# Own attention of a perceiver layer: weighted sums with seven heads' values moving instead of one

**Profile.** How to read it: one execution, slowest core, us unless ns; L and a number is a source line. 1 busy time by engine, 2 the same in 40 slices (tenths; PEclk the granted TensorE clock), 3 DMA queues, 4 the chain that set the end, 5 groups by cost and what they waited for, 6 DMA issues and landing times.

```text
span 356.6 us, 9180 instructions
## 1 busy us (share of the span) xinstructions
PE 326.9 (92%) x3631; PEld 170.0 (48%) x3631; DVE 199.3 (56%) x507; ACT 225.6 (63%) x344; POOL 8.3 (2%) x25
## 2 busy tenths in 40 slices
PE   7989999749999999999998799988999999999994
PEld 7445554424333333333343768973544444444432
DVE  7899999893432243224334767178654355344423
ACT  3679999996999999999999267042122222212211
POOL 3500000000000000000000000000000000000000
PEclk9999999978999999999999999699999999999999
DMA  7711210000000000000000899999799998983210
GB/s 249 259 61 61 65 54 0 2 0 2 2 3 3 2 0 2 2 2 2 2 2 2 317 356 384 347 373 334 220 378 369 363 340 272 374 271 119 62 62 31
DMA packets 19080, 51.23 MB, mean 144 GB/s; under 512 B 1457, under 2 KB 5729, under 8 KB 19041
## 3 DMA queue, kind: packets, MB, share of 16 engines
q1 hardware_dynamic: 14624, 37.71, 31.2%
q10 hardware_dynamic: 4416, 12.98, 10.3%
HBM read 68.26 MB, written 0.26 MB: 192 GB/s over the span
## 4 chain that ended last, share of the span: by engine, by line
PE 42%; ACT 32%; DVE 20%; issue 2%; DMA 2%; SPq 1%; ACTq 0%; DVEq 0%
ACT arena L1034 29%; PE proj L821 10%; PE scores L863 4%; PE scores L885 4%; PE scores L772 3%; DVE arena L1197 3%; DVE arena L1205 3%; PE scores L869 2%; PE scores L836 2%; DVE rs_h L1185 2%; DMA arena<-ctxT_dram 2%; DVE rs_y L1191 2%; PE proj L594 2%; DVE arena L1221 2%; DVE arena L1202 1%
## 5 line engine op out<-in xcount | busy, mean ns | idle before, releaser
L1034 ACT ACTIVATE arena<-scores 128x2048 f32<-128x2048 f32 x85 | 115.5, 1535 | 3.6 <-PE scores L576 3.5
L594 PE MATMUL proj<-arena 128*32 128x256 f32 x1024 | 73.8, 392 | 0.6 <-ACT arena L1034 0.6
L576 PE MATMUL scores<-arena 64*128 64x256 f16 x512 | 43.2, 276 | 10.5 <-ACT arena L1034 8.8
L500 PE MATMUL proj<-arena 128*128 128x512 f16 x192 | 45.7, 379 | 0.0
L1318 DVE TENSOR_SCALAR arena<-proj 128x256 f32 (+1 forms) x16 | 6.8, 424 | 64.7 <-PE proj L594 64.7
L576 PEld LDWEIGHTS scores<-arena 64*128 64x128 f16 x512 | 18.3, 95 | 46.8 <-ACT arena L1034 27.5
L821 PE MATMUL proj<-arena 128*32 128x352 f32 x448 | 38.9, 465 | 0.0
L594 PEld LDWEIGHTS proj<-arena 128*32 128x32 f32 x1024 | 24.9, 110 | 26.9 <-issue 18.4
L1430 DVE COPY arena<-scores 128x256 f32<-128x256 f32 x32 | 13.6, 425 | 30.2 <-PE scores L838 30.2
L968 ACT ACTIVATE arena<-scores 128x1024 f16 (+1 forms) x28 | 29.5, 1062 | 0.4 <-PE scores L520 0.4
L1095 ACT ACTIVATE arena<-scores 128x256 f16<-128x256 f32 x28 | 9.2, 381 | 26.9 <-PE scores L869 26.9
(11 more groups left out here) (226 smaller groups left out, 442.0 us busy)
## 6 DMA issues: line engine op xcount, KB each, us to landing
arena<-moe_w_dram SPq DMA_DIRECT2D x48, 480.0 KB
arena<-moe_w_dram SPq DMA_DIRECT2D x10, 1920.0 KB, 16.4
arena<-moe_w_dram ACTq DMA_DIRECT2D x6, 1920.0 KB, 10.8
arena<-ctxT_dram SPq DMA_DIRECT2D x8, 512.0 KB, 4.4
arena<-moe_w_dram SPq DMA_DIRECT2D x48, 48.0 KB
arena<-moe_w_dram SPq DMA_DIRECT2D x10, 192.0 KB, 17.0
arena<-moe_w_dram ACTq DMA_DIRECT2D x6, 192.0 KB, 13.0
arena<-shared_w_dram SPq DMA_DIRECT2D x1, 960.0 KB
```

The source lines that it names most:

```text
L500: last = nc.tensor.matmul(pj[c % 2][:, :], ctx_hl[:, slot, ch, at:at + P], wkv_hl[:, wh, kt, :], start=(kt == 0 and n == 0), stop=(kt == K ...
L576: last = nc.tensor.matmul(sc[s % 2][:, at:at + 256], k_stage[rows, n % 2, c * P:(c + 1) * P], q_stage[rows, n % 2, 0:256], start=True, sto ...
L594: last = nc.tensor.matmul(pj[n % 2][32 * j:32 * j + 32, 0:2 * P], v_stage[:, n % 2, (4 * cp + 2 * half + two) * 2 * VW:(4 * cp + 2 * half ...
L1034: nc.scalar.activation(probs[s % 4], sc[s % 2][:, 0:pairs * 1024], ACT.Exp, scale=XD ** -0.5 / QK_UP ** 2).then_inc(probs_ready, 1)
```

**Old kernel.**

- time, median of 3 runs: 359.59 us (358.92 to 360.03)
- the profiled execution's own time; its span: 358.34 us; 356.6 us
- busy: PE, ScalarE, VectorE: 92%, 63%, 56% of the span
- mean granted TensorE clock over the span: 0.98
- granted clock, 76 to 82 us, and 82 to 84 us: 0.50, and 0.79
- granted clock, 222 to 223, 223 to 228, 228 to 230 us: 0.90, 0.50, 0.60
- granted clock in the stretches read on either side of these two: 1.00
- PE busy in 72 to 78 us, ahead of and into the first fall: 1.85 us of 6
- own attention, from its first scores to the last weighted sum: 206.1 to 226.3 us

**Reference program.**

```python
# x [2,128,256]: two batches of 128 tokens. Three stages, each with a layernorm and a residual:
x = x + cross_attention(layernorm(x), ctx_2048)      # 32 heads of 8, 2048 context rows
x = x + own_attention(layernorm(x))                  # this change
x = x + experts(layernorm(x))                        # 64 experts, 6 of them per token, and a shared one

def own_attention(x):                                # H = 16 heads, dh = 16, S = 128
    qkv = (x @ W_qkv + b_qkv).reshape(B, S, H, 3 * dh).transpose(0, 2, 1, 3)
    q, k, v = split(qkv, 3, axis=-1)
    weights = softmax(einsum('bhqd,bhkd->bhqk', q / sqrt(dh), k), axis=-1)
    attn = einsum('bhqk,bhkd->bhqd', weights, v)     # the weighted sums
    return attn.transpose(0, 2, 1, 3).reshape(B, S, E) @ W_out + b_out
```

**Change tried.** A weighted sum now takes as its moving operand the values of its own head and of the six heads behind it (fewer where heads run out, counted over both batches: 4, 3, 2 and 1 heads in the last unit), up to 119 columns. Only the first 17 of the columns that it writes are wanted. The sums of a batch lie 17 columns apart instead of 32, so that the next heads' sums overwrite the surplus; the normalization reads them at the new distance. The idle products ahead of the last unit's weighted sums are two instead of three.

```diff
+SV_WIDE = 7
...
+            sv_flat = sv[:, :, :, :].rearrange("p b h d -> p (b h d)")
+
             def self_weigh(u):
 
                 b, s = u // SQ, u % SQ
                 pe.wait_ge(pT_ready, u + 1)
                 for j in range(4):
-                    at = (4 * s + j) * 32
-                    last = nc.tensor.matmul((turn_bank, av)[b][:, at:at + SVW], sprobT[:, u % 2, j * P:(j + 1) * P],
-                                            sv[:, b, 4 * s + j, :], start=True, stop=True, skip_group_check=True)
+
+                    head = b * SH + 4 * s + j
+                    wide = min(SV_WIDE, B * SH - head) * SVW
+                    at = (4 * s + j) * SVW
+                    last = nc.tensor.matmul((turn_bank, av)[b][:, at:at + wide], sprobT[:, u % 2, j * P:(j + 1) * P],
+                                            sv_flat[:, head * SVW:head * SVW + wide], start=True, stop=True,
+                                            skip_group_check=True)
                 last.then_inc(o_ready, 1)
...
                 if u == units - 1:
-                    keep_warm(3, sc[0])
+                    keep_warm(2, sc[0])
...
             def self_norm(b):
 
                 dve.wait_ge(o_ready, SQ * (b + 1))
-                got = (turn_bank, av)[b][:, :].rearrange("p (h d) -> p h d", d=32)
+                got = (turn_bank, av)[b][:, 0:SH * SVW].rearrange("p (h d) -> p h d", d=SVW)
```

**Predicted.** The prediction took TensorE at half clock to bound the stretch from 220.4 to 232.0 us. Five pieces of 6.94 us would shrink to 3.9, 3.0 us less, all on the path: 356.6 us, range 355.7 to 359.2.

**Outcome.** New time over old: 0.9877, so faster.

| | before | after |
|---|---|---|
| time, median (range) | 359.69 us (358.92 to 360.03, 4 runs) | 355.05 us (354.63 to 355.98, 4 runs) |
| ratio, 95% interval | | 0.9877 (0.9852 to 0.9903) |
| the profiled execution's own time; its span | 358.34 us; 356.6 us | 355.98 us; 354.2 us |
| mean granted clock of the profiled execution | 0.98 | 0.987 |
| granted clock, 222 to 230 us | 0.90 falling to 0.50, back to 1.00 near 229.6 us | 1.00 |

The two profiled executions differ by only 2.36 us, so a part of the answer has to be looked for in how executions of one kernel differ.

What follows compares the result with a forecast made beforehand.

Steps and rivals of the forecast that it cites:

- TensorE bounds the stretch: From 220.4 to 232.0 us the chain of waits runs through TensorE almost without a gap, at half clock about 222.8 to 229.6.
- the gain is the clock's: In the five pieces from 223.34 us, added columns keep the clock up; all the gain, 3.0 us, comes from that.
- the wide products are free at full clock: In the weighted sums, 119 columns instead of 17 cost next to nothing: 0.122 us a 128-column product against 0.120.
- the stages behind keep the gain: All 3.0 us are on the path: behind come 2 us of projection, routing and experts, where the chain goes by TensorE.
- the price of the time at half clock: Five pieces from 223.34 us, 6.94 us in all, shrink to 3.9 us together: 3.0 us less.
- the clock falls anyway: The last two units are narrower, so the clock still falls: time near 359.3 us; within 0.3% was given 0.14.
- it falls later: The fall moves into projection and first feed-forward products, costing its 3 us and more: 360.8 us; slower was given 0.07.

**Why the gain was there, and larger than forecast.**

**The main cause.** The kernel went from 359.69 to 355.05 us because the wide products keep TensorE's clock at its upper level through the end of own attention. In three traces with narrow products and nothing in their place, two of the kernel before and one of the changed kernel with the width alone taken back to 17 columns, the granted clock is 0.50 for 6.8, 10.2 and 10.2 us from 220 to 223 us on; in the three others it is 1.00 there. Taking only the width back undid all of the gain (359.66 us, where the kernel before took 359.51 beside it and the changed one 355.05). Keeping the width at 17 and adding one idle 128-column product in each of seven units brought it back but for 0.8 us (355.88 us). So the wide products hold the clock, and idle products beside narrow ones do so too; the closer distance of the sums and the missing idle product do not (the width was taken back with both of them in place, and the idle product put back cost 0.23 us by the traces). The kernel before fits this: of its 35 executions in the experiments, two had a mean clock of 0.987 and 0.990 instead of 0.969 to 0.980, and they took 354.96 and 355.25 us, the time of the changed kernel. Neither of the two was traced.

**That TensorE bounds the stretch, and that the gain is the clock's: right.** In the kernel before, the records call TensorE busy for 17.53 of the 18 us around the fall, and yet its products there take about twice their time: eight records of the last unit 1.52 us on the chain against 0.80 in the changed kernel, eight of the idle products 1.89 against 0.99. From the idle products ahead of the last unit to the residual sum the chain went from 8.7 to 5.6 us.

**That the wide products are free at full clock: right.** Eight loads of the 128x128 weights take 0.97 us in either kernel, and the columns fit beside them: 0.96 us for eight records of 17 columns, 1.05 us for eight of 119. From the start of unit 1's sums to that of unit 5's the chain grew from 7.04 to 7.12 us.

**That the stages behind keep the gain: right as far as the experts.** From the residual sum to the first product of the shared expert it takes 13.09 us before and 13.08 after.

**The size: wrong, and this is the step that failed.** The forecast was 356.6 us, with 355.7 as the lower end of its range; the kernel took 355.05. The forecast had one term, the price of the time at half clock, read from a single execution. There the fall lasted 6.8 us, and the term came to 3.0 us; the range left 0.9 us for more. Against that execution the term was good: own attention went from 31.04 to 27.86 us, 3.18 us. But the fall is not always that long. In another trace of the unchanged kernel it lasted 10.2 us and also slowed unit 6 and the projection: own attention takes 32.69 us there, 4.83 us more than in the changed kernel. With the width alone taken back the fall lasted 10.2 us as well, and own attention takes 32.44 us, 4.58 us more. So the term was 3.2 us in one trace and 4.6 and 4.8 in two others.

The stages begin and end at these pieces of the chain of waits: the turn of h ahead of own attention, the residual sum behind it, and the first product of the shared expert. Here they are for the first trace before, and then for the change:

```profile
201.01 0.67 PE scores L478 x4
232.05 0.70 DVE xres L1418
245.14 1.89 PE scores L772 x8
```

```profile
200.35 0.67 PE scores L479 x4
228.21 0.70 DVE xres L1425
241.29 1.89 PE scores L779 x8
```

The stages of four executions, in us:

| execution | ahead of it | own attention | to the first shared product | experts, end | span |
|---|---|---|---|---|---|
| before, first trace (358.34 us) | 201.01 | 31.04 | 13.09 | 111.46 | 356.6 |
| before, second trace (360.48 us) | 200.30 | 32.69 | 13.09 | 112.62 | 358.7 |
| the change (355.98 us) | 200.35 | 27.86 | 13.08 | 112.91 | 354.2 |
| width taken back (358.48 us) | 199.47 | 32.44 | 13.10 | 111.69 | 356.7 |

Between the second trace and the change, own attention gives 4.83 us and the rest takes 0.33 back: 4.5 us in all, near the 4.64 us between the medians. That is a comparison of two single executions. The stages that the change does not touch differ by up to 1.5 us from one of the four to the next, and the first trace has the shortest expert stage but also the longest way to own attention. So that the fall can be longer than the forecast took it for is shown; that the longer one is the usual one is an inference from two of three traces and from the medians.

The profiled execution's own time gave no sure warning. It was 358.34 us, less than each of the three timed ones (358.92 to 360.03), and it had the short fall; but with the width taken back the profiled execution was the fastest of ten as well (358.48 us), and it had the long one.

The Trainium skill (TensorE: Matmul & The Clock Gate, section "What's actually happening") says that at a kernel's start the number of products that run at the lower clock varies from run to run. These traces show the like in the middle of a kernel: 6.8 and 10.2 us at 0.50 in two executions of one kernel. The Trainium skill (same page, section "HAM oscillation — how this bites in real kernels") puts falls of the clock down to gaps in which TensorE idles. The fall in own attention does not bear that out: the longest idle time of TensorE between 216 and 223 us in the first trace is 0.47 us.

**The forecast's two ways to fail: neither came.** One was that the clock falls anyway, as the last units are narrower because heads run out (68 to 17 columns in the last); it held through them. The other was that it falls later, where it would cost as much. It did not: it is 1.00 in the changed kernel in every window read from 218 to 350 us, and lower again only in the last 4 us of the span.

**What moved in the experts has another cause.** The changed kernel's profiled execution lost 1.45 us of its gain there against the first trace before. For 1.09 us of it, TensorE waited once for the queue that issues the loads of the late experts' weights. The lines of its timeline: the issue that held the queue up and the last one, and TensorE's product behind it, with the idle time before it in brackets.

```profile
335.80 1.54 SPq L399 DMA_DIRECT2D arena<-moe_w_dram  x1
...
341.46 0.07 SPq L399 DMA_DIRECT2D arena<-moe_w_dram  x1
341.60 1.39 PE L828 MATMUL proj<-arena 128*32 128x352 f32 x16 [1.09 <-DVE bv_sb L1432]
```

An issue that took 0.35 us in the first trace before took 1.54; the last issue ended at 341.53 and the product started 0.07 us behind it (the view blames VectorE, whose write had ended 0.8 us before). The second trace of the kernel before has the same:

```profile
340.24 1.61 SPq L398 DMA_DIRECT2D arena<-moe_w_dram  x1
...
345.95 0.07 SPq L398 DMA_DIRECT2D arena<-moe_w_dram  x1
346.10 1.39 PE L821 MATMUL proj<-arena 128*32 128x352 f32 x16 [0.93 <-DVE bv_sb L1425]
```

It does not need the change, as it is in one of the two traces before. It is in both traces with wide products too, and not in that with the width taken back; whether the change makes it more frequent cannot be told from six traces. Where the remaining 0.36 us went is not shown.

**What stays open.** Of the 23 executions of the kernel before that ran beside the experiments, eleven had a mean clock of 0.969 to 0.971, as the second trace has with its two falls of 10.2 us; their median is 361.82 us. Five had 0.979 or 0.980, as the first trace has with two of 6.8 us; their median is 358.53 us. The longer fall in own attention explains 1.65 us of these 3.3 (32.69 against 31.04 us); what the slowest have beyond that was not caught in a trace. Why the fall is short, long or absent in executions of the same instructions was not tried. And the columns were not changed quite by themselves: TensorE's longest wait in the units is 0.47 us in the three traces with the fall, 0.35 with the wide products and next to nothing with the idle ones, and no run kept the wide products and gave the longer wait back.

**What to carry to other kernels.**

Where weight loads set the pace, a wider moving operand can cost next to nothing (1.05 us against 0.96 for eight records here) and may hold TensorE's clock; a row of the windows with the granted clock beside the busy time tells whether there is something to hold. Price a fall of the clock from more than one execution: here the same stretch was worth 3.2 us by one trace and 4.6 and 4.8 us by two others, and the time of the profiled execution did not tell which it was. Idle products can hold the clock as well; seven of them left own attention 0.76 us longer here than the wide products did.

**What the runs showed of the hardware that was not expected.**

Traces of one and the same program had its clock fall for 6.8 us and for 10.2 us; in 2 of 35 executions, by their mean clock and time, it did not fall in this stretch at all. Mean clock alone does not tell the cost: the fastest execution with idle products in the units (355.11 us) had the lowest mean clock of its four, 0.982; it was not traced, but its time leaves little room for a cost of the low stretch. And one slow issue of 1.3 to 1.6 us in the queue of the late experts' weights, in three of six traces, cost TensorE 0.93 to 1.09 us near the end; in a fourth, one of 1.11 us cost 0.34. In the first trace, without one, the last issue ended 0.2 us before the product that needs it: the queue there has little slack.
